# Two steps' score matmuls issued together in a 32-head attention stage

## The diff under test

At every even step TensorE now issues the scores of that step and of the next, each with its own wait for VectorE's reduction two steps back; at odd steps it issues none. The turns, the V products and everything else keep their places in the iterations, and the orders of VectorE and ScalarE stay as they are. The number of instructions that compute is the same.

```diff
-                        upto(pe, s_free, n - 1)
-                        for h in range(2):
-                            p0 = 64 * h
-                            i = pe.matmul(ps[:, 2 * (q % 2) + h, :],
-                                          qs[p0:p0 + 3 * DH, u, i_ * P:(i_ + 1) * P],
-                                          ks[p0:p0 + 3 * DH, 2 * c + u // 4, :],
-                                          start=True, stop=True, skip_group_check=True)
-                        i.then_inc(s_full, 1)
+                        for two in range(2 if q % 2 == 0 else 0):
+                            upto(pe, s_free, n + two - 1)
+                            for h in range(2):
+                                p0 = 64 * h
+                                i = pe.matmul(ps[:, 2 * two + h, :],
+                                              qs[p0:p0 + 3 * DH, u, (i_ + two) * P:(i_ + two + 1) * P],
+                                              ks[p0:p0 + 3 * DH, 2 * c + u // 4, :],
+                                              start=True, stop=True, skip_group_check=True)
+                            i.then_inc(s_full, 1)
```

## The program it belongs to

```python
q = (x @ Wq + bq).reshape(b, l, KVH, GROUPS, HD).transpose(0, 2, 3, 1, 4)   # KVH 8, GROUPS 4, HD 16
k = (ctx @ Wk + bk).reshape(b, s, KVH, HD).transpose(0, 2, 1, 3)
v = (ctx @ Wv + bv).reshape(b, s, KVH, HD).transpose(0, 2, 1, 3)
scores = jnp.einsum('bkgld,bksd->bkgls', q, k) * (1 / sqrt(16)) + mask
attn = softmax(scores, axis=-1)
out = jnp.einsum('bkgls,bksd->bkgld', attn, v).transpose(0, 3, 1, 2, 4).reshape(b, l, H) @ Wo + bo
return layernorm(out + x) * gamma + beta
```

## Where the time went without the edit

| | |
|---|---|
| median of three executions | 4593.94 us (4587.53 to 4596.66) |
| profiled execution: its own time, and its span | 4589.6 us, 4587.5 us |
| TensorE matmul busy | 4056.1 us (88%) |
| VectorE busy | 2695.9 us (59%) |
| ScalarE busy | 1991.9 us (43%) |
| score matmuls L1357, both batches | 512 matmuls, from 178.7 us to 2750.5 us |
| TensorE weight loads idle ahead of L1357, released by VectorE | 87.0 us, 116 times |
| VectorE idle ahead of L1494, released by the scores | 81.1 us |
| granted TensorE clock, mean | 0.948 |

### Its profile

The page is one execution under the profiler, slowest core; times in us unless marked ns, Lnnn a source line. Parts: engine busy times, 40 slices in busy tenths (PEclk is TensorE's granted clock), DMA queues, the critical chain, the costliest instruction groups (busy, mean ns, idle before and its releaser), DMA issues.

```text
span 4587.5 us, 59979 instructions
## 1 busy us (share of the span) xinstructions
PE 4056.1 (88%) x21554; PEld 3049.9 (66%) x21554; DVE 2695.9 (59%) x4228; ACT 1991.9 (43%) x3484; POOL 1156.2 (25%) x1228
## 2 busy tenths in 40 slices
PE   6899699997999977898878996999979999779878
PEld 5655488886888865554665554888868888654546
DVE  2588556556556554666425885556565566546664
ACT  2488334434344422554225883344433344225542
POOL 1542213313123223000216422123222232220002
PEclk9999799998999988998889997999989999889989
DMA  1210101101011021000223101011010110210002
GB/s 66 60 38 17 46 26 42 41 18 46 21 42 42 17 62 43 10 2 0 73 74 69 29 17 51 21 42 42 17 47 28 35 42 17 68 38 9 2 12 71
DMA packets 159349, 165.76 MB, mean 36 GB/s; under 512 B 17862, under 2 KB 122507, under 8 KB 159123
## 3 DMA queue, kind: packets, MB, share of 16 engines
q1 hardware_dynamic: 143762, 146.96, 10.7%
q0 software_dynamic: 15360, 15.76, 2.0%
HBM read 144.84 MB, written 2.10 MB: 32 GB/s over the span
## 4 chain that ended last, share of the span: by engine, by line
PE 67%; DVE 13%; issue 7%; ACT 6%; POOL 2%; DVEq 2%; DMA 1%; POOLq 0%; SPq 0%; ACTq 0%
PE ps L146 16%; PE ps L148 15%; PE ps L147 15%; PE ps L1755 4%; PE ps L1369 3%; DVE w_pt_lo L1887 3%; PE ps L904 2%; DVE w_mx L1870 2%; PE ps L1381 2%; PE ps L886 2%; PE ps L916 2%; PE ps L1357 1%; DVE l_pt L1056 1%; POOL g_qs L1239 1%; ACT w_p L1814 1%
## 5 line engine op out<-in xcount | busy, mean ns | idle before, releaser
L1887 DVE TENSOR_TENSOR w_pt_lo<-ps,w_pt_hi 128x512 fp32r<-128x512 f32 x512 | 335.0, 686 | 154.0 <-ACT w_pt_hi L1821 154.0
L1676 POOL CAST w_wo_hi<-w_raw 128x1024 fp32r<-128x1024 f32 x32 | 35.0, 1094 | 1325.5 <-PE ps L148 1325.5
L1821 ACT ACTIVATE w_pt_hi<-ps 128x512 fp32r<-128x512 f32 x512 | 281.3, 596 | 200.6 <-PE ps L1755 200.6
L1494 DVE CUSTOM_DVE_ANT_0 g_units<-ps,g_mask 128x1024 f32<-128x1024 f32 x256 | 311.3, 1218 | 81.2 <-PE ps L1357 81.1
L1870 DVE TENSOR_REDUCE w_mx<-ps 128x1 f32<-128x1024 f32 x256 | 312.1, 1219 | 31.4 <-PE ps L148 29.7
L1755 PE MATMUL ps<-ident,w_p 128*128 128x128 f32 x2048 | 279.0, 275 | 39.7 <-DVE w_pt_lo L1887 39.7
L1369 PE MATMUL ps<-ident,g_units 128*128 128x128 f32 x2048 | 290.7, 283 | 20.4 <-ACT g_turned L1448 18.1
L1440 ACT ACTIVATE g_units<-g_units,g_nmx 128x1024 f32<-128x1024 f32 x256 | 294.6, 1151 | 18.7 <-DVE g_nmx L1494 15.7
L1755 PEld LDWEIGHTS ps<-ident,w_p 128*128 128x128 f32 x2048 | 235.2, 140 | 96.4 <-DVE w_pt_lo L1887 67.0
L1369 PEld LDWEIGHTS ps<-ident,g_units 128*128 128x128 f32 x2048 | 221.2, 142 | 100.1 <-issue 64.2
L148 PE MATMUL ps<-w_wv_hi,CT_lo 128*128 128x256 f32 x1024 | 285.9, 279 | 0.0
(11 more groups left out here) (362 smaller groups left out, 10670.1 us busy)
## 6 DMA issues: line engine op xcount, KB each, us to landing
w_raw<-in_L_xattn_wk SPq DMA_DIRECT2D x32, 512.0 KB, 3.6
w_raw<-in_L_xattn_wq SPq DMA_DIRECT2D x32, 512.0 KB, 3.6
w_raw<-in_L_xattn_wv SPq DMA_DIRECT2D x32, 512.0 KB, 3.8
w_raw<-in_L_xattn_wo SPq DMA_DIRECT2D x32, 512.0 KB, 3.6
mlp_raw<-in_L_xattn_w_fc SPq DMA_DIRECT2D x64, 256.0 KB, 2.8
mlp_raw<-in_L_xattn_mlp_w SPq DMA_DIRECT2D x64, 256.0 KB, 2.8
g_qs<-g_q_hi POOLq DMA_DIRECT2D x256, 32.0 KB, 1.9
ctx_nat<-in_ctx SPq DMA_DIRECT2D x4, 1024.0 KB, 13.2
```

Of the source, the lines that this page charges most:

```text
L1494: dve.tensor_tensor_reduce(units[:, q % U, :].rearrange("p (h w) -> p h w", h=2), ps[:, 2 * (q % 2):2 * (q % 2) + 2, :], mask[:, q % 4, :] ...
L1821: act.activation(pt.h[:, x[2] % 4, :], ps[:, T_BANK + tn % 2, :], ACT.Copy).then_inc(t_hi, 1)
L1887: dve.tensor_tensor(pt.l[:, x[2] % 4, :], ps[:, T_BANK + tn % 2, :], as_f32(pt.h[:, x[2] % 4, :]), ALU.subtract).then_inc(t_free, 1)
```

## Timing with the edit

The kernel needs nearly the same time, 0.21% less.

The changed kernel took 4581.69 us (median, 4577.17 to 4587.86) against 4594.12 us for the kernel before, a ratio of 0.9979 with a 95% interval of 0.9969 to 0.9989: faster by 0.21%, where 4606 us had been forecast. Measured again on another occasion beside the kernel before, the ratio was 0.9983 (0.9972 to 0.9994). The profiled execution's span is 4575.4 us, 12.1 us shorter than before.

The account below looks back on a forecast made before the run. TensorE was taken as nearly the limit, busy 280.91 of 297 us; 0.34 us lost in 64 groups, 22 us, 5/8 unhidden, 14 us, about 2 us given back: 4606 us, range 4588 to 4626.

Parts of the forecast that it names:

- only the order on TensorE changes: 32-head stage: no instruction is removed, only TensorE's order changes; four steps' work stays 7.8 us.
- a loss in the plain steps: Four-step groups in the 32-head stage: 0.34 us lost in each of 64 groups, 22 us before hiding.
- nothing where a projection hides the wait: About 3 of 8 groups hold query projection, fold or output projection, which hide the wait: 5/8 x 22 = 14 us.
- forecast for these groups, 8.32 us: Four steps after the change: 7.8 us of TensorE work and 0.52 us idle.
- the idle time before at 0.18 us: Four steps before the change: 7.98 us measured less 7.8 us of TensorE work leaves 0.18 us idle.
- the wait that the prediction named: Score pair at step 4k waits for VectorE's reduction of step 4k - 1: 0.52 us idle per four steps.
- Its chain through VectorE, 1.97 us: Ahead of the pair at step 4k: 0.05 + 0.61 (turn copy) + 1.21 (reduction) + about 0.1 us for signals.
- the 14 us that the prediction had as the loss: Whole kernel: 5/8 of 22 us, the new waits left where projections or the fold don't hide them.
- The rival with which the prediction closed: VectorE and ScalarE stay ahead, about half of 32 us idle TensorE vanishes: 4578 us; faster by over 0.2% had chance 0.13.

Follow-up runs that it names:

- three attempts: Paired scores with evenly spaced V products, plus: fold later, 4564.77 us; ScalarE/VectorE later at projection, reciprocals, fold, 4558.65 us; only reciprocals' copy later, 4553.35 us.

## Looking back

### Why the prediction was wrong

The prediction said slower, 4606 us; the kernel became faster by about 12 us. **The main cause: TensorE needs less time for the same matmuls when two steps' scores stand side by side.** One step's two score matmuls take 0.43 us up to the next turns, two steps' four take 0.66 us. TensorE's busy time in the 32-head stage fell by about 10 us in each of the two batches, and half of that was left as shorter time (9.5 us in both together). With the two score groups kept in the same iteration but separated by the turns, the kernel took 4591.57 us, a ratio of 1.0009 to the kernel before: the adjacency is the gain, and not that VectorE has scores earlier.

The step that failed was the prediction's sentence that only the order on TensorE changes: it took TensorE's work in four steps, 4 x 1.45 us for scores and turns and 2 x 1.00 us for V products, to be 7.8 us before and after. What the runs showed in its place:

- Score matmuls work on 48 rows in one half or the other of the array, turns on all 128. With score matmuls on all 128 rows, turns to scores took 0.79 us instead of 1.02 us, four score matmuls about twice two (0.93 and 0.46 us behind a projection, 1.03 and 0.57 us behind V products), and pairing gained nothing: 4613.22 us against 4613.37 us, with stages 3.2 and 3.5 us longer in the traces. With the 48-row matmuls issued twice, four took 0.66 us. So 0.66 us for four is 0.23 us for each concurrent pair of matmuls and about 0.20 us for each visit to the scores on the way to the turns. The way in costs 0.23 us more than to 128-row scores when it comes from turns, 0.10 us when it comes from a projection (0.88 against 0.78 us) and nothing when it comes from V products (1.00 us to either; they are of a third shape, 128 rows by 32 columns). This agrees with the Trainium skill, which says in "TensorEngine Tiling (Array Packing)", section Key Properties, that a change of the tiling mode drains TensorE; the prices are those of the runs here.
- The two matmuls of a step do run at the same time: with all four of a pair on the same rows they took 1.11 us instead of 0.66 us. That is what the Trainium skill's "TensorE: Matmul & The Clock Gate", Part 3: Packing small matmuls, says of matmuls on different row groups, and the trace agrees.
- Summed over four plain steps, the changed order needs 2 x 0.66 for scores, 3 x 1.02 + 0.79 for turns and 2 x 1.00 for V products, 7.17 us instead of 7.8 us. Over 64 groups of four that would be 40 us. The 0.79 us for turns ahead of other turns is an estimate, taken from turns ahead of 128-row scores, since turns behind turns always had to wait.

Where the saving went: in plain steps, nearly all of it into waits. Of the 9.5 us that the two stages became shorter, the 38 groups of four plain steps gave 1.3 us; the 6 groups that hold a projection of queries gave 4.6 us, the 12 with output projections 2.9 us, and the 6 with the reciprocals and the fold 0.8 us. The prediction had this the other way round: a loss in the plain steps, and nothing where a projection hides the wait.

Four plain steps took 8.20 to 8.46 us before in most cases, 8.22 to 8.27 us after, so 1.05 to 1.10 us of them is idle in the changed kernel. The prediction's forecast for these groups, 8.32 us, was near the truth. It was so for two wrong terms that cancelled, work and waits. Its comparison failed as well: it took one of the shortest groups of the trace, 7.98 us, as the state before, and so put the idle time before at 0.18 us, where most groups had 0.4 to 0.66 us. In the steps without V products TensorE had 1.45 us of work each, faster than ScalarE and VectorE followed, and waited, once for 0.50 us at a group of turns.

The idle time of the changed kernel's four steps lies at two places. First, two groups of turns now stand back to back with one set of banks between them, and the second waits for ScalarE's copy out of the first: 1.49 us from start to start where 0.79 us is work, 0.70 us in four steps. The copy ended at 373.43 us and the turns started at 373.57 us. The kernel before has the same 1.50 us between these turns (377.81 to 379.31), with a step's scores in it; taking the scores out from between them saved nothing there. The prediction's sum had VectorE's copy, but not this one. Second, at the pair that has only turns ahead of it the four score matmuls take 1.06 us to the turns (374.61 to 375.67) and not 0.66 us. Of these 0.40 us, 0.21 us is the wait that the prediction named, for VectorE's reduction of the step before: the second score group often starts 0.55 us after the first, not 0.34 us. The remaining 0.19 us is again ScalarE's copy, which ended at 375.53 us. The prediction had put the wait for VectorE at 0.52 us. Its chain through VectorE, 1.97 us, was right (2.06 us from the end of the turns, 373.10, to the second score group, 375.16), but TensorE had by then stood waiting for the copy, so less of the chain was left to wait for.

In the version with 128-row scores, where pairing saves nothing, pairing made the stage 3.2 and 3.5 us longer in the two batches, about half of the 14 us that the prediction had as the loss.

The rival with which the prediction closed, that both engines get ahead when they are fed two scores at once, that half of TensorE's idle time vanishes and 4578 us results, came near in time, but not by its mechanism: VectorE did wait less for scores (50.2 us instead of 81.2 us), but TensorE's idle time in a stage rose from about 15 us to 20.9 and 20.1 us. With one half of the V products moved between the two groups of turns behind each pair, so that turns never follow turns, the waits vanished in most plain steps, four of them took 7.41 us, exactly TensorE's work, and the kernel 4554.2 us (0.9927; 0.9932 when measured again). With that move alone, scores one step at a time, it took 4578.57 us (0.998). So the gain of 0.2% is what the waits left of a larger one.

What stays open: about 2.6 us of the profiled difference lie outside the stage and were not traced. Whether the 0.20 us and 0.23 us are a drain each, or in part weights that aren't loaded ahead over a change of rows, was not separated. The traces show that the loads differ: behind 48-row scores the turns' first weight load never starts more than 0.03 us ahead of the first turn in the kernel before (both at 377.81 us), behind 128-row scores it mostly starts 0.23 us ahead (386.51 against 386.74 us). The steps with the fold, 11.5 us in the evenly spaced version, where TensorE's pieces sum to less, were not mended by three attempts.

### What to carry to other kernels

Price a matmul by its neighbours: count how often TensorE goes from one row shape to another, and subtract start times across each change, instead of multiplying one piece's time by the number of pieces. Group the matmuls of the odd shape, and then put other work between operations that share a buffer, since the grouping takes away what stood between them: here grouping alone gave 0.2%, spacing alone 0.2%, and both 0.7%. As the state before take an average over several periods, not the one that fits the sum best.

### What the hardware showed unasked

Whether two concurrent 48-row matmuls beat two serial 128-row ones depends on what stands ahead of them. From the start of eight V products through the scores to the turns it took 1.42 us with 48 rows (382.40 to 383.82) and 1.56 us with 128 rows; from the start of a projection's three matmuls it was 1.33 us with 48 rows and 1.24 to 1.27 us with 128. Between turns neither price could be read, as the next turns waited for ScalarE's copy: start to start most often 1.49 us with 48 rows and 1.44 us with 128. The 128-row version's stages were 3.3 and 3.4 us longer (299.1 us against 295.8 us in the first batch). An estimate from these numbers says why: about 45 times in a batch scores follow V products, at 0.13 us more each, which is 6 us, and some of it comes back behind the projections.
